# A new issue order on five engines in a fused attention and mixture-of-experts kernel

## The chip, the cores and the metric

One Trainium2 chip, all eight cores, each with four of the 32 sequences; the cores exchange nothing. The time is the device time of the slowest core in microseconds, as the median of the runs. A core has a TensorE (PE) for products, a VectorE (DVE), a ScalarE (ACT), a GpSimd (POOL) and SyncE (SP), which here only issues DMAs. Each engine runs its own instructions in their order and waits for the others by semaphores.

## What is computed

x has 32 sequences of 128 tokens of 128 features; the context has the same shape. Two residual steps:

```python
x = x + tanh(g_xattn) * attention(layernorm(x), ctx, ctx, mask, Wq, bq, ..., Wo, bo)   # 16 heads of 8
x = x + tanh(g_ffn) * ffn(layernorm(x))

def ffn(x):                       # each token split into 8 parts t of 16 features
    h = x @ Wm + bm
    w = softmax(t @ expert_emb)   # 16 experts, the best 2 kept
    eo = gelu(t @ W1[e] + b1[e]) @ W2[e] + b2[e]
    return (sum of the 2 chosen eo, weighted) @ Wo + bo
```

## The kernel before

A core's four sequences b are treated as two halves g of two sequences (256 tokens, `N`). The order of every engine is written out by hand: a list of calls at the end of each engine's block, each call a small function that waits for its semaphores and issues a few instructions. What stands later in the list of an engine waits behind what stands earlier.

**Front.** `k_proj`, `v_proj`, `x_turn` (transposes the normalised x of a half) and `q_proj` (L916 to L944) project a half. ScalarE takes the results out of PSUM (`keys`, `keys_high`, `queries`, `v_copy`, `x_copy`, `quads`). Copies of keys and queries with all but one head of a group of four set to zero, `k_diag` and `q_diag`, four for each half, are made by `keys_apart` and `queries_apart` on VectorE (L479, L486), GpSimd (L300) and ScalarE (L827, L849). For each sequence b and each i of four groups of heads, `peak_mask` and `peak_product` (L949, L970) form bf16 scores in one of two PSUM banks, and VectorE's `peak(b, i)` (L461) takes the row maxima. `max_turn(b)` transposes them, `shift(b)` spreads them, `score_masks`, `scores` (L1006) and `shifted` (L1016) form the exact scores minus the maxima in four banks, ScalarE's `exps(b, h)` (L796) exponentiates them, `values_sum` and `weights_sum` (both L1025) sum, `denominator` and `attended` (L504, L509) divide. `attn_out(g)` (L1048), `residual(g)`, `ln2_stats(g)`, `rstd` on GpSimd, `ln2(g)` and `x2_turn(g)` (L924) end a half's attention, `h_proj(g)` and `logits(g)` (L1064, L1072) start its experts.

**Experts.** h is split into three bf16 parts (`h_split` on ScalarE; `h_parts` and `low`, of half 0 on VectorE, of half 1 on GpSimd) and goes through DRAM (SP: three stores and a load) into the stacked operand `h_stk`; the first two parts of half 0 are stacked by TensorE instead (`first_stacks`, `ahead_copy`). W1 is split into three bf16 parts too: ScalarE rounds `w1_raw` to `w1_off` (L852), GpSimd adds to get `w1_left` (L323), ScalarE rounds that (L856), GpSimd adds to get `w1_stk` (L343). The loop has 32 units n: `first_product(n)` (L1141, two products into one of two pairs of banks), a gelu on ScalarE of 128x1024 (L896, five buffers `hid`), and for every second unit `second_product(k)` (L1158) into one of two banks. `behind(n)` puts the second half's chain and the gates between the units: `gates_turn(g)` (L1086) transposes a half's gate shares, `repeat_gates(k)` (L1105) repeats them over the rows. Output k leaves its bank with bias by ScalarE (`SCALAR_OUTPUTS`, after unit n) or VectorE (`biased`), up to k = 11, and is multiplied by its gates later (`gated_held`); from k = 12 `rep_copy` and `gated` do it. GpSimd adds pairs (`add_sides`, L385), `sum_experts` and the projections end the program.

The gates of a half are some twenty small steps on VectorE and GpSimd: `peak_logit`, `logits_shift`, `best_ranks`, `top_rank`, `chosen`, `leave_out`, `second_ties`, `second_ranks`, `both`, `kept` (L616), then `gate_shares` and `share_parts` on GpSimd (L392 to L404). On GpSimd `h_parts(1)` (L355 to L359) stands behind the shares of half 0. `first_product(16)`, the first of half 1, waits for the load of `h_stk` of half 1.

Eight products of zeros (`WARM_UP`) and three more (`WARM_ON`) run at the start, before data is there.

Of the kernel before, what the change touches and what calls it, by code (L numbers as in the profile page):

```python
# [1399 lines left out]
```

## Time and profile before

| | us |
|---|---|
| median of the runs shown | 96.14 (96.03 to 96.2, 3 runs) |
| the profiled execution, its own time | 96.35 |
| span of its slowest core (core 2) | 94.7 |
| spans of the eight cores | 93.0 to 94.7 |
| TensorE busy on core 2 | 81.6 (86%) |
| VectorE busy | 63.7 (67%) |
| ScalarE busy | 60.5 (64%) |
| GpSimd busy | 42.9 (45%) |

Digits are left out of tile names in the rows (w_raw is `w1_raw`, x is x0, x1 or x2 by context). A line number is that of the function that issues, and one line can serve several calls.

### The profile page before, as it was taken

The page shows a single profiled execution, that of the slowest core. Times are in us where ns is not written, and L with a number is a line of the kernel's source. Part 1 is how long each engine was busy: PE and PEld are TensorE (multiplying, and loading weights), DVE is VectorE, ACT ScalarE, POOL GpSimd, SP SyncE. Part 2 cuts the span into 40 slices and gives each one's busy share as a digit, 9 for nine tenths or more (in the row PEclk, how much of TensorE's full clock was granted, in tenths as well). Part 3 has the DMA queues.
Part 4 walks back from the last instruction along what each step waited for, and adds up shares of the span by engine and source line. Part 5 has one row for each costly group of instructions (what it writes and reads, how often), then busy time and mean ns, then how long its engine had stood idle before and what let it go on. Part 6 is the DMA issues. An engine that isn't in the chain of part 4 may idle for free.

```text
span 94.7 us, 2296 instructions; the slowest of 8 cores (93.0 to 94.7 us)
## 1 busy us (share of the span) xinstructions
PE 81.6 (86%) x705; PEld 36.1 (38%) x705; DVE 63.7 (67%) x135; ACT 60.5 (64%) x86; POOL 42.9 (45%) x58
## 2 busy tenths in 40 slices
PE   3985959999999979849959299989999999999980
PEld 1353515322746343537421133223333343334470
DVE  1248688894993797477068983899799555577840
ACT  3442964598840340387448679998989999988110
POOL 6930296550889327000002027852517899744100
PEclk9999999999999999995799999999999999999998
DMA  0969991000000000032400001125100000000002
GB/s 22 229 176 318 277 296 73 3 3 7 0 0 17 0 0 3 7 104 68 119 0 0 0 7 50 36 83 144 23 0 7 0 0 0 3 0 7 0 22 89
DMA packets 4801, 5.20 MB, mean 55 GB/s; under 512 B 326, under 2 KB 4022, under 8 KB 4662
## 3 DMA queue, kind: packets, MB, share of 16 engines
q1 hardware_dynamic: 4646, 4.85, 18.2%
...
q14 instruction: 5, 0.04, 0.2%
...
## 4 chain that ended last, share of the span: by engine, by line
PE 71%; DVE 12%; issue 8%; ACT 4%; DVEq 1%; ACTq 0%
PE psum L1158 15%; PE psum L1141 14%; PE psum L1025 8%; PE psum L949 7%; PE psum L1006 5%; PE psum L912 4%; PE psum L1105 4%; PE psum L970 3%; DVE rden L504 2%; DVE xn L451 2%; PE psum L1174 2%; DVE m_sb L461 2%; PE psum L924 2%; ACT hid L896 1%; PE psum L936 1%
## 5 line engine op out<-in xcount | busy, mean ns | idle before, releaser
L896 ACT ACTIVATE hid<-psum 128x1024 f32<-128x1024 f32 x32 | 31.4, 1025 | 5.5 <-PE psum L1141 5.4
L1141 PE MATMUL psum<-h_stk,w_stk 128*128 128x512 bf16 x64 | 19.3, 389 | 0.4 <-ACT hid L896 0.3
L1158 PE MATMUL psum<-hid,sb_e 128*32 128x512 f32 x128 | 17.0, 604 | 0.0
L461 DVE TENSOR_REDUCE m_sb<-psum 128x4 f32<-128x512 f32 x16 | 10.8, 688 | 3.3 <-PE psum L970 3.3
L289 POOL TENSOR_TENSOR rs<-ve,minus_half 128x2 f32<-128x2 f32 x4 | 2.8, 708 | 21.6 <-DVE ve L446 21.6
L796 ACT ACTIVATE prob<-psum 128x1024 f32<-128x1024 f32 x8 | 7.8, 1024 | 6.9 <-PE psum L1016 6.9
L1141 PEld LDWEIGHTS psum<-h_stk,w_stk 128*128 128x128 bf16 x64 | 4.8, 98 | 14.6 <-issue 14.0
L385 POOL TENSOR_TENSOR w_rep<-w_rep 128x512 f32<-128x512 f32 x7 | 8.8, 1279 | 3.4 <-DVE w_rep L655 2.7
L504 DVE RECIPROCAL rden<-psum 128x128 f32<-128x128 f32 x4 | 3.8, 958 | 5.5 <-PE psum L1025 5.5
L637 DVE TENSOR_TENSOR w_rep<-psum,prob 128x512 f32<-128x512 f32 x8 | 5.5, 687 | 2.4 <-PE psum L1105 2.4
L1105 PE MATMUL psum<-gT,repb 128*128 128x256 bf16 x32 | 6.1, 273 | 0.0
L949 PE MATMUL psum<-mask_qb,identb 128*128 128x512 bf16 x16 | 5.8, 380 | 0.3 <-DVE m_sb L461 0.2
L970 PE MATMUL psum<-k_diag,q_quads 128*128 128x512 bf16 x16 | 5.9, 380 | 0.0
L1025 PE MATMUL psum<-prob,v_blk 128*32 128x128 f32 x128 | 5.2, 311 | 0.4 <-issue 0.2
L817 ACT ACTIVATE q_quads<-psum,sb_a 32x256 bf16<-32x256 f32 x8 | 3.7, 466 | 2.6 <-PE psum L936 2.4
L949 PE MATMUL psum<-mask_kb,identb 128*128 128x512 bf16 x16 | 4.8, 379 | 0.5 <-ACT prob L796 0.3
L912 PE MATMUL psum<-warm 128*128 128x512 bf16 x8 | 3.6, 625 | 1.6 <-DVE warm L664 1.6
L924 PE MATMUL psum<-sb_b,xn 128*128 128x128 f32 x8 | 1.7, 288 | 3.7 <-DVE xn L451 3.7
L631 DVE TENSOR_SCALAR prob<-psum,sb_a 128x512 f32<-128x512 f32 x5 | 3.7, 743 | 1.6 <-PE psum L1158 1.6
L1025 PEld LDWEIGHTS psum<-prob,v_blk 128*32 128x32 f32 x128 | 3.9, 124 | 1.9 <-issue 1.8
L1105 PEld LDWEIGHTS psum<-gT,repb 128*128 128x128 bf16 x32 | 3.1, 98 | 3.8 <-issue 0.4
L1006 PE MATMUL psum<-q_diag,k_full 32*128 32x512 f32 x32 | 4.6, 640 | 0.0
...
## 6 DMA issues: line engine op xcount, KB each, us to landing
...
w_raw<-w SPq DMA_DIRECT2D x1, 512.0 KB, 9.2
sb_d<-pack_d SPq DMA_DIRECT2D x1, 384.0 KB, 8.5
...
h_stk<-h_scr SPq DMA_DIRECT2D x1, 384.0 KB, 4.3
...
```

The costliest lines, as they stand in the source:

```text
L385: nc.gpsimd.tensor_tensor(z[:, g, 0, f, :], z[:, g, 0, f, :], z[:, g, 1, f, :], ALU.add).then_inc(z_sum, 1)
L461: nc.vector.reduce_max(m_sb[:, b, i, 0:IN_QUAD], peak_bank[k % 2].rearrange("p (j n) -> p j n", n=S), AXX).then_inc(m_ready, 1)
L796: nc.scalar.activation(prob[:, b % PROB_BUFS, 2 * h:2 * h + 2, :].rearrange("p i n -> p (i n)"), psum[:, 2 * h:2 * h + 2, :].rearrange("p ...
L896: nc.scalar.activation(hid[:, n % HID_BUFS, :], psum[:, slot:slot + 2, :].rearrange("p k n -> p (k n)"), ACT.Gelu).then_inc(hid_sb, 1)
L912: mm(peak_bank[0], warm[:, 0:P], warm[:, :], start=True, stop=True)
L949: mm(dst[:, :], identb[:, :], mask_tile[:, b, :].unsqueeze(1).broadcast_to([P, IN_QUAD, S]), start=True, stop=False, skip_group_check=True)
L970: mm(peak_bank[k % 2], q_quads[:, g, i, first:first + S], k_diag[:, b, :, :].rearrange("p j n -> p (j n)"), start=False, stop=True, skip_g ...
L1006: mm(score_bank[i], k_full[rows, g, first:first + S], q_diag[rows, b, :, :].rearrange("p j n -> p (j n)"), start=False, stop=False, skip_g ...
L1025: last = mm(dst[c * 32:(c + 1) * 32, :], factor(c, j), prob[:, b % PROB_BUFS, c, j * S:(j + 1) * S], start=(j == 0), stop=(j == IN_QUAD - 1))
L1105: last = mm(rep_bank(k)[:, odd * N:(odd + 1) * N], repb[:, first:first + P], gT[:, g, pair, :], start=True, stop=True)
L1141: last = mm(bank[2 * (n % 2) + k], w1_stk[:, tile * P:(tile + 1) * P], h_stk[:, g, pair, :].rearrange("p f n -> p (f n)"), start=True, sto ...
L1158: last = mm(y_bank[k % 2][t * 32:(t + 1) * 32, :], at["w2"][:, tile * 32:(tile + 1) * 32], hid[:, slot, t % 2 * 2 * N:(t % 2 + 1) * 2 * N] ...
```

## The change

It puts calls of all the lists into another order and moves some copies to another engine. On TensorE the peaks of later sequences come behind the scores of earlier ones. The two roundings of W1 stand ahead of `exps(0)` and `exps(1)` on ScalarE, GpSimd's two sums with them. VectorE makes all four `k_diag` of half 1 (before two, ScalarE the others), three `q_diag` of half 0 and two of half 1 (before two and one); ScalarE makes one `q_diag` of half 0 (before one of half 1), GpSimd two of half 1 (before two of each half). In the loop the second half's `attn_out`, `x2_turn` and `h_proj` stand behind units 2, 6 and 7, the gate steps and outputs at other units. `keep_warm` adds five products of zeros, three ahead of `logits(0)` and two behind.

The diff, with indentation and unchanged lines cut:

```diff
-GATES_AT = (13, 23)
-REP_AT = {15 + k if k < FH else 16 + k: k for k in range(OUTPUTS)}
-SCALAR_OUTPUTS = {3: 0, 12: 4, 15: 6, 19: 8, 21: 9, 23: 10, 25: 11}
+GATES_AT = (12, 23)
+REP_AT = {14: (0, 1), 16: (2,), 17: (3,), 18: (4,), 20: (5, 6), 22: (7,), 25: (8, 9), 27: (10,), 28: (11,), 29: (12,), 30: (13, 14), 31: (15,)}
+SCALAR_OUTPUTS = {3: 0, 5: 1, 11: 4, 15: 5, 17: 7, 21: 8, 25: 11}
...
 values(0)
-queries_apart(0, (0, 1))
-values(1)
 pool.wait_ge(tanh_ready, 2)
 nc.gpsimd.tensor_scalar(tbo[:, :], at["bo"], tgx[:, 0:1], None, ALU.mult).then_inc(tb_ready, 1)
-queries_apart(1, (1, 2))
+values(1)
+queries_apart(1, (0,))
+pool.wait_ge(w1_off_ready, 1)
+nc.gpsimd.tensor_tensor(w1_left[:, :], w1_raw[:, :], w1_off[:, :], ALU.add).then_inc(w1_left_ready, 1)
+queries_apart(1, (2,))
+pool.wait_ge(w1_off_ready, 2)
+pool.wait_ge(w1_left_ready, 1)
+nc.gpsimd.tensor_tensor(w1_stk[:, :], w1_left[:, :], w1_off[:, :], ALU.add).then_inc(w1_ready, 1)
 pool.wait_ge(e_in, 16)
 nc.gpsimd.tensor_copy(pickb[:, :], at["pick"]).then_inc(pick_ready, 1)
-pool.wait_ge(w1_off_ready, 1)
-nc.gpsimd.tensor_tensor(w1_left[:, :], w1_raw[:, :], w1_off[:, :], ALU.add).then_inc(w1_left_ready, 1)
-pool.wait_ge(w1_left_ready, 1)
+pool.wait_ge(w1_ready, 1)
 pool.wait_ge(v_sb, HALVES)
 pool.wait_ge(tb_ready, 1)
 pool.wait_ge(pick_ready, 1)
...
 pool.wait_ge(tb_ready, 1)
 for g in range(HALVES):
     residual_bias(g, x2[:, g, :], x_of[g], tbo, xn_ready, xb_ready)
-pool.wait_ge(w1_off_ready, 2)
-nc.gpsimd.tensor_tensor(w1_stk[:, :], w1_left[:, :], w1_off[:, :], ALU.add).then_inc(w1_ready, 1)
 rstd(0, ve2, rs2, ln2_ve, ln2_rs)
...
 for g in range(HALVES):
     pool.wait_ge(tb_ready, 2)
     residual_bias(g, x2[:, g, :], x2[:, g, :], tbf, x2n_ready, x2b_ready)
+second_ranks(1)
 powers(1)
-second_ranks(1)
 both(1)
 kept(1)
 gate_shares(1)
...
 dve.wait_ge(x0_in, 16)
 stats(0, x_of[0], bn1, mv1, ve1, ln1_bn, ln1_mv, ln1_ve)
-keys_apart(0, (0, 1))
 norm1(0)
-keys_apart(0, (2,))
+keys_apart(0, (1, 2, 0))
 mask_bias(mask_qi, mask_qb, mq_in, mq_ready)
 keys_apart(0, (3,))
 dve.wait_ge(c_in, 16)
 stats(1, x_of[1], bn1, mv1, ve1, ln1_bn, ln1_mv, ln1_ve)
 mask_bias(mask_ki, mask_kb, mk_in, mk_ready)
 peak(0, 0)
+norm1(1)
 peak(0, 1)
-norm1(1)
 peak(0, 2)
+queries_apart(0, (0,))
+keys_apart(1, (0,))
+queries_apart(0, (1,))
 peak(0, 3)
-queries_apart(0, (2, 3))
+queries_apart(0, (2,))
+keys_apart(1, (2, 1))
+shift(0)
 peak(1, 0)
-keys_apart(1, (0,))
-shift(0)
 peak(1, 1)
-keys_apart(1, (1,))
+keys_apart(1, (3,))
 peak(1, 2)
+queries_apart(1, (1,))
 peak(1, 3)
 peak(2, 0)
 shift(1)
+queries_apart(1, (3,))
 peak(2, 1)
-peak(2, 2)
-queries_apart(1, (0,))
-peak(2, 3)
 denominator(0)
 attended(0)
-peak(3, 0)
+peak(2, 2)
+peak(2, 3)
 shift(2)
 denominator(1)
 attended(1)
+peak(3, 0)
 peak(3, 1)
 residual(0)
 ln2_stats(0)
...
 denominator(2)
 h_parts(0)
 low(0, h_part, h_left, h_mid, h_low)
+peak_logit(0, 1)
 attended(2)
-peak_logit(0, 1)
 logits_shift(0)
 ahead_copy()
 best_ranks(0)
 top_rank(0, 1)
+chosen(0, 1)
+gate_sum(0)
 denominator(3)
 attended(3)
-chosen(0, 1)
+leave_out(0)
+peak_logit(0, 2)
 residual(1)
 ln2_stats(1)
-leave_out(0)
-peak_logit(0, 2)
-gate_sum(0)
 second_ties(0)
+second_ranks(0)
 ln2(1)
-second_ranks(0)
+top_rank(0, 2)
 gate_inverse(0)
-top_rank(0, 2)
 chosen(0, 2)
 both(0)
 kept(0)
-biased(1)
 biased(2)
 peak_logit(1, 1)
 logits_shift(1)
 best_ranks(1)
 top_rank(1, 1)
-biased(3)
 gate_root(1)
 chosen(1, 1)
+leave_out(1)
+peak_logit(1, 2)
+biased(3)
+gates_copy(0)
+second_ties(1)
 gate_over(1)
-leave_out(1)
+gated_held(0)
+top_rank(1, 2)
 gate_rise(1)
-gates_copy(0)
-peak_logit(1, 2)
-biased(5)
-second_ties(1)
-gated_held(0)
 gated_held(1)
-top_rank(1, 2)
+chosen(1, 2)
+biased(6)
+gated_held(2)
+gated_held(3)
 gate_sum(1)
-chosen(1, 2)
-gated_held(2)
 gate_inverse(1)
-gated_held(3)
-biased(7)
-for k in range(4, FH):
-    gated_held(k)
+gated_held(4)
+gated_held(5)
+gated_held(6)
+biased(9)
+gated_held(7)
 gates_copy(1)
-for k in range(FH, HELD):
-    gated_held(k)
-for k in range(HELD, OUTPUTS):
-    rep_copy(k)
-    gated(k)
+biased(10)
+gated_held(8)
+gated_held(9)
+gated_held(10)
+gated_held(11)
+rep_copy(12)
+gated(12)
+rep_copy(13)
+rep_copy(14)
+gated(13)
+gated(14)
+rep_copy(15)
+gated(15)
 finish(1, x2[:, 0, :], fin_bank[SEQ][:, 0:N])
 for b in range(SEQ):
...
-def keys_apart(heads):
-    act.wait_ge(k_high, 2)
+def queries_apart(g, heads):
+    act.wait_ge(q_all, g + 1)
     for j in heads:
-        nc.scalar.activation(k_diag[:, SEQ:SEQS, j, :], k_bf[:, 1, :].rearrange("p (b n) -> p b n", n=S),
-                             ACT.Copy, scale=col(C_HEAD + j)).then_inc(diag_ready[1], 1)
+        nc.scalar.activation(q_diag[:, g * SEQ:(g + 1) * SEQ, j, :], q_full[:, g, :].rearrange("p (b n) -> p b n", n=S),
+                             ACT.Copy, scale=col(C_HEAD + j)).then_inc(q_diag_ready[g], 1)
+def h_split(g, source):
+    with_bias(g, h_part[:, g, 0, :], source, h_ps, C_BM, h_high)
+    nc.scalar.activation(hT[:, g, :], source[:, 0:N], ACT.Identity, bias=col(C_BM)).then_inc(h_full, 1)
 keys_high(0)
 keys(0)
+x_copy(0)
 v_copy(0)
-x_copy(0)
-quads(0, (0, 1))
+quads(0, (0,))
 queries(0)
-quads(0, (2, 3))
+quads(0, (1,))
+keys(1)
+quads(0, (2,))
+keys_high(1)
 v_copy(1)
-keys_high(1)
-keys(1)
+quads(0, (3,))
+queries_apart(0, (3,))
 x_copy(1)
-keys_apart((2, 3))
-quads(1, (0,))
+act.wait_ge(w1_in, 16)
+nc.scalar.activation(w1_off[:, :], w1_raw[:, :], ACT.Copy, scale=col(C_W1A)).then_inc(w1_off_ready, 1)
+quads(1, (0, 1))
 queries(1)
-quads(1, (1,))
+quads(1, (2,))
 exps(0, 0)
 exps(0, 1)
-quads(1, (2, 3))
-act.wait_ge(q_all, 2)
-nc.scalar.activation(q_diag[:, SEQ:SEQS, 3, :], q_full[:, 1, :].rearrange("p (b n) -> p b n", n=S),
-                     ACT.Copy, scale=col(C_HEAD + 3)).then_inc(q_diag_ready[1], 1)
-act.wait_ge(w1_in, 16)
-nc.scalar.activation(w1_off[:, :], w1_raw[:, :], ACT.Copy, scale=col(C_W1A)).then_inc(w1_off_ready, 1)
+quads(1, (3,))
+act.wait_ge(w1_left_ready, 1)
+nc.scalar.activation(w1_off[:, :], w1_left[:, :], ACT.Copy, scale=col(C_W1B)).then_inc(w1_off_ready, 1)
 exps(1, 0)
 exps(1, 1)
-act.wait_ge(w1_left_ready, 1)
-nc.scalar.activation(w1_off[:, :], w1_left[:, :], ACT.Copy, scale=col(C_W1B)).then_inc(w1_off_ready, 1)
-def h_split(g, source):
-    with_bias(g, h_part[:, g, 0, :], source, h_ps, C_BM, h_high)
-    nc.scalar.activation(hT[:, g, :], source[:, 0:N], ACT.Identity, bias=col(C_BM)).then_inc(h_full, 1)
 exps(2, 0)
 exps(2, 1)
 act.wait_ge(x2T_ps, 1)
...
 def behind(n):
-    if n == 5:
+    if n == 6:
         act.wait_ge(x2T_ps, 2)
         nc.scalar.copy(x2T[:, 1, :], turn_bank[:, 0:N]).then_inc(x2T_sb, 1)
     if n == 7:
+def keep_warm(count):
+    for _ in range(count):
+        mm(peak_bank[1], warm[:, 0:P], warm[:, :], start=True, stop=True)
...
 k_proj(0)
+x_turn(0)
 v_proj(0)
-x_turn(0)
 q_proj(0)
 peak_mask(0, 0)
+k_proj(1)
 peak_mask(0, 1)
+peak_product(0, 0)
 v_proj(1)
-peak_product(0, 0)
 peak_product(0, 1)
-k_proj(1)
 peak_mask(0, 2)
 peak_product(0, 2)
+x_turn(1)
+score_masks(0, 0)
 peak_mask(0, 3)
-x_turn(1)
+peak_mask(1, 0)
 peak_product(0, 3)
-score_masks(0, 0)
-peak_mask(1, 0)
+q_proj(1)
+peak_product(1, 0)
 score_masks(0, 1)
-peak_product(1, 0)
+peak_mask(1, 1)
 max_turn(0)
-peak_mask(1, 1)
-q_proj(1)
+scores(0)
 peak_product(1, 1)
+shifted(0)
 peak_mask(1, 2)
-scores(0)
 peak_product(1, 2)
-shifted(0)
 peak_mask(1, 3)
 peak_product(1, 3)
+score_masks(1, 0)
 peak_mask(2, 0)
+score_masks(1, 1)
 peak_product(2, 0)
-score_masks(1, 0)
 max_turn(1)
+scores(1)
+values_sum(0)
 peak_mask(2, 1)
-score_masks(1, 1)
+shifted(1)
 peak_product(2, 1)
+weights_sum(0)
 peak_mask(2, 2)
-scores(1)
+score_masks(2, 0)
 peak_mask(2, 3)
 peak_product(2, 2)
-shifted(1)
-values_sum(0)
+score_masks(2, 1)
 peak_product(2, 3)
-weights_sum(0)
-score_masks(2, 0)
+values_sum(1)
 peak_mask(3, 0)
-score_masks(2, 1)
+max_turn(2)
+weights_sum(1)
+peak_mask(3, 1)
+scores(2)
 peak_product(3, 0)
-max_turn(2)
-values_sum(1)
-peak_mask(3, 1)
-weights_sum(1)
-scores(2)
 peak_product(3, 1)
 shifted(2)
 attn_out(0)
 peak_mask(3, 2)
+peak_product(3, 2)
 peak_mask(3, 3)
 score_masks(3, 0)
-peak_product(3, 2)
 peak_product(3, 3)
+score_masks(3, 1)
 values_sum(2)
-score_masks(3, 1)
 max_turn(3)
 scores(3)
 x2_turn(0)
 weights_sum(2)
 h_proj(0)
 shifted(3)
+keep_warm(3)
 logits(0)
+keep_warm(2)
 first_stacks()
 values_sum(3)
 first_product(0)
...
-    if n == 1:
+    if n == 2:
         attn_out(1)
-    if n == 4:
+    if n == 6:
         x2_turn(1)
-    if n == 6:
+    if n == 7:
         h_proj(1)
     if n == 8:
         logits(1)
     if n in GATES_AT:
         gates_turn(GATES_AT.index(n))
-    if n in REP_AT:
-        repeat_gates(REP_AT[n])
+    for k in REP_AT.get(n, ()):
+        repeat_gates(k)
```

## Rows read from the trace of the kernel before

**Rows 1.** The cores: span and mean granted clock of two of the eight.
```profile
core 0: 93.1 us, clock 0.997
...
core 2: 94.7 us, clock 0.978
```

**Rows 2.** Windows of core 2: busy us of each engine, granted clock, DMA share, GB/s.
```profile
core 2: us, PE busy (x) PEld busy (x) DVE busy (x) ACT busy (x) POOL busy (x), PEclk, DMA share, GB/s
13.50:37.50 24.00, 22.97 (x257) 10.61 (x257) 18.74 (x35) 11.80 (x17) 14.64 (x17) 1.00 0.06 20
42.90:46.90 4.00, 4.00 (x65) 2.33 (x67) 1.58 (x4) 2.50 (x4) 0.00 (x0) 0.58 0.32 92
48.96:68.52 19.56, 17.32 (x110) 5.74 (x111) 15.56 (x36) 16.38 (x21) 8.56 (x14) 1.00 0.16 41
68.52:91.75 23.23, 23.23 (x188) 9.99 (x185) 15.85 (x27) 18.44 (x23) 12.88 (x14) 1.00 0.01 2
```

**Rows 3.** TensorE's timeline, core 2: start, us, line, operation, count, [idle before <-releaser].
```profile
13.58 0.41 PE L924 MATMUL psum<-sb_b,xn 128*128 128x128 f32 x2 [1.01 <-DVE xn L451]
...
17.07 1.14 PE L1006 MATMUL psum<-q_diag,k_full 32*128 32x512 f32 x8
...
28.04 1.08 PE L1025 MATMUL psum<-prob,v_blk 128*32 128x128 f32 x32 [0.20 <-DVE attnT L509]
...
37.53 0.42 PE L924 MATMUL psum<-sb_b,xn 128*128 128x128 f32 x2
...
40.89 0.68 PE L1072 MATMUL psum<-sb_e,hT 128*128 128x128 f32 x4 [0.96 <-ACT hT L861]
...
42.34 1.02 PE L1116 MATMUL psum<-h_part,pickb 128*96 128x256 bf16 x6 [0.78 <-DVE h_part L492]
...
48.96 0.68 PE L1048 MATMUL psum<-sb_d,attnT 128*128 128x128 f32 x4 [1.18 <-DVE attnT L509]
...
53.88 0.41 PE L924 MATMUL psum<-sb_b,xn 128*128 128x128 f32 x2 [1.84 <-DVE xn L451]
...
67.86 0.61 PE L1141 MATMUL psum<-h_stk,w_stk 128*128 128x512 bf16 x2
```

**Rows 4.** VectorE's timeline, core 2.
```profile
6.41 0.48 DVE L479 TENSOR_SCALAR k_diag<-k_bf,sb_a 128x256 bf16<-128x256 bf16 x2 [1.27 <-ACT k_bf L780]
...
17.92 0.35 DVE L479 TENSOR_SCALAR k_diag<-k_bf,sb_a 128x256 bf16<-128x256 bf16 x1
...
24.38 1.50 DVE L486 TENSOR_SCALAR q_diag<-q_full,sb_a 128x256 f32<-128x256 f32 x1
...
55.61 0.43 DVE L616 TENSOR_TENSOR share<-ex,picked 128x256 f32<-128x256 f32 x1 [0.17 <-DVE picked L609]
```

**Rows 5.** SP's queue in time, core 2: when loads are issued.
```profile
3.90 0.43 SPq L244 DMA_DIRECT2D w_raw<-w  x1
...
63.15 0.33 SPq L261 DMA_DIRECT2D h_stk<-h_scr  x1
```

**Rows 6.** DMA issues, core 2: KB, and us from issue to landing.
```profile
w_raw<-w SPq DMA_DIRECT2D x1, 512.0 KB, 9.2
...
h_stk<-h_scr SPq DMA_DIRECT2D x1, 384.0 KB, 4.3
```

**Rows 7.** ScalarE's timeline, core 2: the exponentials of sequences 0 and 1.
```profile
18.95 1.94 ACT L796 ACTIVATE prob<-psum 128x1024 f32<-128x1024 f32 x2 [0.91 <-PE psum L1016]
...
24.09 1.94 ACT L796 ACTIVATE prob<-psum 128x1024 f32<-128x1024 f32 x2 [0.64 <-PE psum L1016]
```

**Rows 8.** GpSimd's timeline, core 2.
```profile
17.71 1.82 POOL L300 TENSOR_SCALAR q_diag<-q_full,sb_a 128x256 f32<-128x256 f32 x2 [1.85 <-ACT q_full L780]
...
23.59 2.13 POOL L323 TENSOR_TENSOR w_left<-w_raw,w_off 128x1024 f32<-128x1024 f32 x1 [3.45 <-ACT w_off L852]
...
60.80 0.67 POOL L359 TENSOR_TENSOR h_part<-h_left,h_part 128x256 bf16<-128x256 f32 x1
```

**Rows 9.** TensorE's timeline on core 0, the turn of x2 and the second attention output.
```profile
37.43 0.42 PE L924 MATMUL psum<-sb_b,xn 128*128 128x128 f32 x2
...
47.38 0.68 PE L1048 MATMUL psum<-sb_d,attnT 128*128 128x128 f32 x4 [1.17 <-DVE attnT L509]
```

More of the change, by code:

```diff
@@ L821, in queries @@
                 with_bias(g, q_full[:, g, :], q_bank[g], q_ps, C_BQ, q_all)
-            def keys_apart(heads):
-                act.wait_ge(k_high, 2)
+            def queries_apart(g, heads):
+                act.wait_ge(q_all, g + 1)
                 for j in heads:
-                    nc.scalar.activation(k_diag[:, SEQ:SEQS, j, :], k_bf[:, 1, :].rearrange("p (b n) -> p b n", n=S),
-                                         ACT.Copy, scale=col(C_HEAD + j)).then_inc(diag_ready[1], 1)
-            keys_high(0)
-            keys(0)
-            v_copy(0)
-            x_copy(0)
-            quads(0, (0, 1))
-            queries(0)
-            quads(0, (2, 3))
-            v_copy(1)
-            keys_high(1)
-            keys(1)
-            x_copy(1)
-            keys_apart((2, 3))
-            quads(1, (0,))
-            queries(1)
-            quads(1, (1,))
-            exps(0, 0)
-            exps(0, 1)
-            quads(1, (2, 3))
-            act.wait_ge(q_all, 2)
-            nc.scalar.activation(q_diag[:, SEQ:SEQS, 3, :], q_full[:, 1, :].rearrange("p (b n) -> p b n", n=S),
-                                 ACT.Copy, scale=col(C_HEAD + 3)).then_inc(q_diag_ready[1], 1)
-            act.wait_ge(w1_in, 16)
-            nc.scalar.activation(w1_off[:, :], w1_raw[:, :], ACT.Copy, scale=col(C_W1A)).then_inc(w1_off_ready, 1)
-            exps(1, 0)
-            exps(1, 1)
-            act.wait_ge(w1_left_ready, 1)
-            nc.scalar.activation(w1_off[:, :], w1_left[:, :], ACT.Copy, scale=col(C_W1B)).then_inc(w1_off_ready, 1)
+                    nc.scalar.activation(q_diag[:, g * SEQ:(g + 1) * SEQ, j, :], q_full[:, g, :].rearrange("p (b n) -> p b n", n=S),
+                                         ACT.Copy, scale=col(C_HEAD + j)).then_inc(q_diag_ready[g], 1)
             def h_split(g, source):
@@ L861, in h_split @@
                 nc.scalar.activation(hT[:, g, :], source[:, 0:N], ACT.Identity, bias=col(C_BM)).then_inc(h_full, 1)
+            keys_high(0)
+            keys(0)
+            x_copy(0)
+            v_copy(0)
+            quads(0, (0,))
+            queries(0)
+            quads(0, (1,))
+            keys(1)
+            quads(0, (2,))
+            keys_high(1)
+            v_copy(1)
+            quads(0, (3,))
+            queries_apart(0, (3,))
+            x_copy(1)
+            act.wait_ge(w1_in, 16)
+            nc.scalar.activation(w1_off[:, :], w1_raw[:, :], ACT.Copy, scale=col(C_W1A)).then_inc(w1_off_ready, 1)
+            quads(1, (0, 1))
+            queries(1)
+            quads(1, (2,))
+            exps(0, 0)
+            exps(0, 1)
+            quads(1, (3,))
+            act.wait_ge(w1_left_ready, 1)
+            nc.scalar.activation(w1_off[:, :], w1_left[:, :], ACT.Copy, scale=col(C_W1B)).then_inc(w1_off_ready, 1)
+            exps(1, 0)
+            exps(1, 1)
             exps(2, 0)
```

## The prediction, before the result

> **What bounds the kernel now.** After the page's busy times I read the view of the cores, as the slowest sets the time: core 0 keeps a granted clock of 0.997 and ends 1.6 us before core 2, which has 0.978 [rows 1]. Then the windows of core 2, by stage [rows 2]. From 42.9 to 46.9 the mean clock is 0.58: mostly the 1.2 GHz level, and in the other stages 2.4. From 48.96 to 68.52 TensorE is busy 17.32 of 19.56 and ScalarE 16.38: neither is full, they wait for each other and for the second half's chain. From 68.52 TensorE is busy without a break to its last product at 91.75; order can win nothing there, so what earlier stages give arrives at the end undiminished. Up to 37.5 it is also busy 22.97 of 24.00, but that counts drains. By the distance from start to start (0.22 for a product of 512 bf16 columns, 1.07 for the eight of `scores`, 1.01 for the 32 of `values_sum` or `weights_sum`, each a little under its row's time) its work from `x_turn(1)` at 13.58 to `x2_turn(0)` at 37.53 is about 21.2 us of 23.95. Last, TensorE's timeline gives the places [rows 3]: it waits 0.96 for h, 0.78 ahead of `first_stacks`, 1.18 ahead of `attn_out(1)`, 1.84 ahead of `x2_turn(1)`.
>
> **Part 1, the front, to `x2_turn(0)`.** I follow the new order by hand with core 2's durations.
>
> `norm1(0)` no longer stands behind two key copies, for which VectorE sat idle 1.27 until 6.41 [rows 4]; it takes that idle time, and `q_proj(0)` comes some 0.6 earlier, now with `v_proj(0)` ahead of it. `norm1(1)` goes ahead of `peak(0,1)`, so `x_turn(1)` can start at 11.7 instead of 13.58. ScalarE is late next: with keys, `v_copy(1)`, `quads(0)` and its new `q_diag` ahead, `x_copy(1)` ends about 13.05.
>
> The W1 rounding moves to there. w1 is issued at 3.90 and lands 9.2 later, 13.1 [rows 5, 6]: ScalarE waits 0.1. Queued behind the rounding are `quads(1)` and `queries(1)`, which come at 14.3 to 15.6; `exps(0)` behind them waits for scores anyway. The second rounding waits for GpSimd's `w1_left` and has `exps(1)` behind it: it can start at 18.95, `exps(1)` at 22.6 (below), so it costs nothing while that cover of 2.5 lasts. `scores(0)` follows its last `q_diag`, now VectorE's, at 14.6; then `shift(0)` and `shifted(0)`, and `exps(0)` starts at 16.5 instead of 18.95 [rows 7].
>
> What is late next is VectorE. GpSimd runs a `q_diag` from 15.75 (after `queries(1)`) to 16.65, then `w1_left`, 2.13, to 18.8. VectorE comes to `queries_apart(1,(1,))` at 17.8. Before, the same operation fell into the same `w1_left` (23.59 to 25.72) and took 1.50, ending just behind it [rows 4, 8]. Cost between 0 and 1.1; I take an end at 18.95 (0.75 late), since the nearest row is the identical pair. Then `peak(1,3)` ends at 19.55, `max_turn(1)` at 19.7, `scores(1)` at 20.9, `values_sum(0)`, now ahead of `shifted(1)`, at 21.9, and `shifted(1)` at 22.4: `exps(1)` 22.6 instead of 24.09 [rows 7]. `weights_sum(0)` ends at 23.7, reciprocal and product take 1.4, and `values_sum(1)` starts at 25.4 instead of 28.04 [rows 3]: before, the long `q_diag` and a peak stood ahead of that reciprocal on VectorE. From there the steps to `x2_turn(0)` are as many as before with little moved, except that TensorE does not wait for attended rows: 35.1 instead of 37.53. **Minus 2.45.** Bounds: no gain at all, and 21.2 of work straight from 11.7, 32.9, a gain of 4.6.
>
> Of the other exchanged copies, VectorE takes two `k_diag` from ScalarE at 0.2 each and two `q_diag` from GpSimd at 0.4, in its waits for peaks. One matters: the fourth `k_diag(1)` reaches VectorE at 16.9, inside `w1_left`. No row has that pair. The nearest is a `k_diag` at 17.92 inside GpSimd's `q_diag` (17.71 to 19.53), which took 0.35 [rows 4, 8]. Bounds 0.2 and 1.9, the rest of `w1_left`; I take 0.35.
>
> The Trainium skill (SBUF — State Buffer, Who interferes with whom) says that a VectorE tensor-scalar copy in a two-port mode and a GpSimd instruction exclude each other for the whole instruction. The 1.50 us agrees with that, the 0.35 us does not; by that rule the fourth copy would wait as well.
>
> **Part 2, the zero products.** Five products of 512 columns, 1.1 us at 2.4 GHz and 2.2 at 1.2, stand in the waits of 0.96 and 0.78 [rows 3]. At the full level both groups (0.65, 0.43) fit and cost nothing; at half they overrun by 0.4 together. Core 0 kept its clock across the same gaps, core 2 lost it; with the gaps filled I expect every core to keep it. From `x2_turn(0)` to `attn_out(1)` core 0 took 9.95 and core 2 11.43 [rows 3, 9]. **Minus 1.45.** Bounds 0 and 1.5. The loop's first product then starts at 41.9, ScalarE's table load ends last and sets the first gelu, 42.6, and `attn_out(1)` starts at 45.1.
>
> **Part 3, the loop up to product 16.** `attn_out(1)` stands behind product 2 instead of 1, `x2_turn(1)` behind 6 instead of 4, `h_proj(1)` behind 7 instead of 6. So TensorE no longer sits 1.84 ahead of `x2_turn(1)` with ScalarE starving behind it: products 5 and 6 go first. In exchange some 0.7 ahead of `attn_out(1)` and 0.1 to 0.4 around each moved step stay. From the second gelu (44.1) to the sixteenth ScalarE has 15 gelus at 0.97 (two calls of that size take 1.94 [rows 7]), three outputs at some 0.6 and about 1.45 of copies and tanh: 17.8, to which I add 0.5 of waits. TensorE could start product 16 about 62.1 instead of 67.86 [rows 3].
>
> But a DMA is late there. Product 16 needs the second half's h_stk. Before, `kept(0)` ended at 56.04, `h_parts(1)`, behind the shares on GpSimd, at 61.47; the load was issued at 63.15 and landed 4.3 later, 67.45, only 0.4 ahead of product 16 [rows 3 to 6, 8]. Nothing shortens that 11.4. `kept(0)` itself moves to 51.3, 6.2 behind `attn_out(1)` instead of 7.08, because three gate steps now run ahead of `residual(1)`. Landing 62.7, product 16 at 62.75: a new wait of 0.6. That is 5.1 less than 67.86, so beyond the first two terms this part gives **minus 1.2**. Bounds: minus 1.8 with no wait for the DMA, and 0.
>
> **Tail.** From product 16 to the end TensorE took 23.89. One repeat product (0.22) is already done by then; the last repeat waits for `rep_copy(13)`, which now has `gated(12)` ahead of it on VectorE, 0.3. Gate turn, repeats and outputs are otherwise exchanged without a change in number (seven outputs on ScalarE, five on VectorE), and TensorE's work covers them. **Plus 0.05.**
>
> The sum on core 2: -2.45 - 1.45 - 1.2 + 0.05 = -5.05. On cores where the second input pack lands up to a microsecond later than on core 2 the front gains less, and such a core may then be the last: +0.4, my estimate. The profiled execution took 96.35 (0.2 above the median of 96.14), which gives 91.7, and for the median **91.5**.
>
> **The rivals.**
> A, the lock: the fourth `k_diag` waits for `w1_left` too. `peak(1,2)` then starts at 18.95, the `q_diag` follows, and `peak(1,3)` ends at 20.55 instead of 19.55: +1.0, 92.5. For it speaks the row of 1.50, against it that of 0.35. Chance 0.22. This is what the Trainium skill's rule gives.
> B, the zero products don't do what they say: some core still falls to 1.2 GHz. +1.45, 92.9. Against it: hardly a gap is left between 35 and 45. 0.13.
> C, TensorE's own work bounds the front, as 22.97 busy of 24.00 could mean [rows 2]: nothing is gained there, 93.9. Against it the count of 21.2. 0.07.
> D, slower: the 1.2 GHz level holds from `x2_turn(0)` on through the part of the loop that ScalarE sets, where TensorE has small gaps. Each us of TensorE's work there costs another one; it decides from 5.05 us of such work, and with 9 of it the time is 91.5 + 9 = 100.5. For it: the clock did fall at its beginning. Against it: it was 1.00 from 48.96 to 68.52 with larger gaps [rows 2]. 0.04.
>
> **How the numbers follow.** Forecast 0.52, no net effect 0.02, the rest as above. The range is 89.9 to 93.5: downward the `q_diag` not held (0.5), no wait for h_stk (0.6) and 0.5 more in the front; upward A and B, and nearly C. About 0.2% is what a measurement of this kernel can tell from no change. Faster 0.94, same 0.02, slower 0.04.
>
> **What would show it.** Right: the clock at its full level in every slice; `x2_turn(0)` near 35 and the loop's first product near 42; a `q_diag` of about 1.2 on VectorE inside `w1_left`; product 16 idle for 0.4 to 1 until the load of h_stk. Wrong: a `k_diag` of 1.9 (A), a clock of 0.5 between 35 and 47 (B), `x2_turn(0)` near 37 (C), or TensorE idle for over 1.5 on any one wait, which none of these has.

## The result, and the profile after

| | before | after |
|---|---|---|
| median of the runs, us | 96.15 (6 runs) | 95.46 (6 runs) |
| ratio after to before, 95% interval | | 0.9929 [0.9906, 0.9951] |
| span of the slowest core in the profile | 94.7 | 93.8 |

The kernel became 0.7 us faster; 4.65 were forecast, and 95.46 lies above the range. The profiled execution took 95.33; one of the six runs, of 97.38 with a core at a clock of 0.981, was in the slower state and is left out of the ratio. The cores (span, mean granted clock):

```profile
core 0: 93.8 us, clock 0.998
core 1: 93.5 us, clock 1.000
core 2: 93.4 us, clock 1.000
...
core 7: 92.5 us, clock 1.000
```

No core lost its clock here (core 2 had 0.978 [rows 1]), and yet the slowest span is only 0.9 shorter. TensorE's timeline on core 0, with the steps of [rows 3] and the waits ahead of them:

```profile
12.84 0.41 PE L935 MATMUL psum<-sb_b,xn 128*128 128x128 f32 x2 [0.58 <-DVE xn L452]
...
20.80 0.38 PE L960 MATMUL psum<-mask_qb,identb 128*128 128x512 bf16 x1 [1.00 <-DVE m_sb L462]
...
38.14 0.41 PE L935 MATMUL psum<-sb_b,xn 128*128 128x128 f32 x2
...
48.08 0.68 PE L1064 MATMUL psum<-sb_d,attnT 128*128 128x128 f32 x4 [0.73 <-DVE attnT L510]
...
53.12 0.41 PE L935 MATMUL psum<-sb_b,xn 128*128 128x128 f32 x2 [0.43 <-DVE xn L452]
...
66.75 0.38 PE L1157 MATMUL psum<-h_stk,w_stk 128*128 128x512 bf16 x1 [1.57 <-DMA h_stk<-h_scr]
...
85.16 0.38 PE L1121 MATMUL psum<-gT,repb 128*128 128x256 bf16 x2 [0.29 <-DVE w_rep L644]
...
90.49 0.61 PE L1216 MATMUL psum<-sb_e,attnT 128*128 128x128 f32 x4
```

`x_turn(1)` comes earlier than in [rows 3] (12.84, forecast 11.7), but `x2_turn(0)` at 38.14 later (forecast 35.1, before 37.53). From the one to the other it took 23.96 us before and 25.30 now; over the eight cores the means are 23.97 and 25.32, with under 0.2 between the cores. The first large wait stands at 20.80, 1.00 for a row maximum of VectorE. The last stands ahead of product 16: 1.57 for the load of h_stk; on the other cores it is 0.81 or more. VectorE and GpSimd in the front, core 0:

```profile
11.31 1.18 DVE L452 TENSOR_SCALAR xn<-sb_c,mv,rs 128x128 f32<-128x128 f32 x2
...
18.32 1.73 DVE L480 TENSOR_SCALAR k_diag<-k_bf,sb_a 128x256 bf16<-128x256 bf16 x1
...
20.57 0.44 DVE L487 TENSOR_SCALAR q_diag<-q_full,sb_a 128x256 f32<-128x256 f32 x1
...
23.13 0.99 DVE L487 TENSOR_SCALAR q_diag<-q_full,sb_a 128x256 f32<-128x256 f32 x1
```
```profile
11.34 0.72 POOL L311 TENSOR_TENSOR v_blk<-hT,sb_d 128x256 f32<-128x256 f32 x1 [0.33 <-DMA sb_d<-pack_d]
...
17.84 2.12 POOL L320 TENSOR_TENSOR w_left<-w_raw,w_off 128x1024 f32<-128x1024 f32 x1
19.95 0.92 POOL L300 TENSOR_SCALAR q_diag<-q_full,sb_a 128x256 f32<-128x256 f32 x1
21.84 2.13 POOL L324 TENSOR_TENSOR w_stk<-w_left,w_off 128x1024 bf16<-128x1024 f32 x1 [0.97 <-ACT w_off L871]
...
51.06 1.00 POOL L289 TENSOR_TENSOR rs<-ve,minus_half 128x2 f32<-128x2 f32 x1 [13.18 <-DVE ve L447]
```

Read the two together. The fourth `k_diag` starts inside `w_left` (17.84 to 19.96) and ends just behind it, 1.73 instead of 0.35 [rows 4], on every core 1.72 to 1.80 (with nothing beside it a `k_diag` takes 0.28); the peak behind it is the one that TensorE waits for at 20.80. This is rival A's delay. The last `q_diag` is held likewise by `w_stk`, and `norm1(1)` (11.31) by `v_blk`. But the `q_diag` at 20.57 starts inside GpSimd's own `q_diag` and takes 0.44, little more than the 0.34 that it takes alone. And far behind, the second half's `rstd` (`rs`, 51.06) takes 1.00.

The exponentials (ScalarE, core 0), against 18.95 and 24.09 in [rows 7]:

```profile
18.03 1.94 ACT L809 ACTIVATE prob<-psum 128x1024 f32<-128x1024 f32 x2 [0.76 <-PE psum L1032]
...
24.99 1.94 ACT L809 ACTIVATE prob<-psum 128x1024 f32<-128x1024 f32 x2 [3.35 <-PE psum L1032]
```

`exps(1)`, forecast for 22.6, comes later than before; ScalarE stands idle for 3.35.

### The profile page after: what moved, and what is told of

Read it like the earlier page. It is cut to its first block, busy times and chain, and to the rows that moved or that the text cites. A ratio compares the mean times of both kernels' runs of the same rounds, so it can differ in the third digit from the quotient of the medians.

```text
span 93.8 us, 2304 instructions; the slowest of 8 cores (92.5 to 93.8 us)
## 1 busy us (share of the span) xinstructions
PE 80.3 (86%) x701; PEld 35.0 (37%) x710; DVE 65.3 (70%) x139; ACT 59.9 (64%) x84; POOL 41.6 (44%) x56
## 3 DMA queue, kind: packets, MB, share of 16 engines
HBM read 3.98 MB, written 1.05 MB: 54 GB/s over the span
## 4 chain that ended last, share of the span: by engine, by line
PE 59%; DMA 10%; DVE 10%; issue 10%; POOL 7%; DVEq 1%; ACT 0%; POOLq 0%; SPq 0%; ACTq 0%
PE psum L1174 9%; PE psum L1041 9%; PE psum L960 8%; PE psum L1157 8%; DMA h_stk<-h_scr 5%; PE psum L1022 5%; DMA x_sb<-x 4%; PE psum L1121 3%; PE psum L981 3%; PE psum L1190 2%; POOL rs L289 2%; DMA h_scr<-h_part 2%; DVE xn L452 2%; PE psum L1032 1%; PE psum L935 1%
## 5 line engine op out<-in xcount | busy, mean ns | idle before, releaser
L1157 PE MATMUL psum<-h_stk,w_stk 128*128 128x512 bf16 x59 | 17.3, 381 | 2.3 <-DMA h_stk<-h_scr 1.6
L1121 PE MATMUL psum<-gT,repb 128*128 128x256 bf16 x32 | 5.4, 272 | 0.3 <-DVE w_rep L644 0.3
L981 PE MATMUL psum<-k_diag,q_quads 128*128 128x512 bf16 x13 | 4.9, 378 | 0.2 <-issue 0.2
L1041 PE MATMUL psum<-prob,sb_d 128*32 128x128 f32 x128 | 4.3, 276 | 0.3 <-issue 0.3
L638 DVE TENSOR_TENSOR w_rep<-psum,v_blk 128x512 f32<-128x512 f32 x4 | 2.7, 690 | 2.7 <-PE psum L1121 2.7
L1174 PEld LDWEIGHTS psum<-hid,sb_e 128*32 128x32 f32 x128 | 2.6, 108 | 5.0 <-issue 4.8
L1041 PE MATMUL psum<-prob,v_blk 128*32 128x128 f32 x128 | 4.3, 276 | 0.0
```

The lines of the kernel that those rows point to most:

```text
L638: nc.vector.tensor_tensor(gate_rows(z, k).rearrange("p f n -> p (f n)"), rep_bank(k)[:, :], held(k), ALU.mult).then_inc(rep_read, 1)
L981: mm(peak_bank[k % 2], q_quads[:, g, i, first:first + S], k_diag[:, b, :, :].rearrange("p j n -> p (j n)"), start=False, stop=True, skip_g ...
L1041: last = mm(dst[c * 32:(c + 1) * 32, :], factor(c, j), prob[:, b % PROB_BUFS, c, j * S:(j + 1) * S], start=(j == 0), stop=(j == IN_QUAD - 1))
L1121: last = mm(rep_bank(k)[:, odd * N:(odd + 1) * N], repb[:, first:first + P], gT[:, g, pair, :], start=True, stop=True)
L1157: last = mm(bank[2 * (n % 2) + k], w1_stk[:, tile * P:(tile + 1) * P], h_stk[:, g, pair, :].rearrange("p f n -> p (f n)"), start=True, sto ...
L1174: last = mm(y_bank[k % 2][t * 32:(t + 1) * 32, :], at["w2"][:, tile * 32:(tile + 1) * 32], hid[:, slot, t % 2 * 2 * N:(t % 2 + 1) * 2 * N] ...
```

## The experiments

All ratios are to the kernel before, run on the same chip beside them. "Front" is the time from `x_turn(1)` to `x2_turn(0)`, as the mean of the eight cores.

**e1, the fourth k_diag early.**

```diff
-keys_apart(1, (0,))
+keys_apart(1, (0, 3))
...
 peak(1, 1)
-keys_apart(1, (3,))
```

> The changed kernel with one call moved: the fourth k_diag of half 1 goes to VectorE's earlier slot beside the first, before w1_left begins. Theory (the port held by w1_left delays the front): this k_diag takes about 0.3 instead of 1.73, but the q_diag(1,1) behind it then falls into w1_left itself and is held to its end, so peak(1,3) comes only about 0.75 earlier; x2_turn(0) 0.5 to 0.8 earlier, the end as much: ratio to the kernel before about 0.985 to 0.988 instead of 0.993. Rival (TensorE's own work bounds the front, the 1.73 is in a gap): x2_turn(0) and the ratio unmoved, 0.993.

Measured: 0.9906 [0.9883, 0.9929], front 24.42. Holding the fourth copy cost the front 0.90, close to the 1.0 of rival A and more than the 0.5 to 0.8 expected. Little of it reached the end: product 16 now waits 1.53 for h_stk instead of 1.08 (means).

**e2, the second held copy moved too:** to behind `shift(1)`, together with e1.

```diff
 peak(1, 2)
-queries_apart(1, (1,))
...
 shift(1)
-queries_apart(1, (3,))
+queries_apart(1, (1, 3))
```

> The same, and q_diag(1,1) moved behind shift(1), next to q_diag(1,3), so that no VectorE copy falls into w1_left. Theory of the held port: peak(1,3) about 1.6 earlier, x2_turn(0) 1.2 to 1.6 earlier than in the changed kernel, ratio about 0.977 to 0.981; the two q_diag are then held by w1_stk, which costs nothing as VectorE waits there for a product. Rival (TensorE bounds the front): 0.993. If only the first copy matters, as in the run with one call moved.

Measured: 0.9898 [0.988, 0.9917], front 24.24, the wait at product 16 1.77. Of the 1.08 that both moves won in the front, 0.69 is given back there.

**e3, GpSimd splits the second half's h ahead of the shares of half 0.**

```diff
 gate_shares(0)
+h_parts(1)
 share_parts(0)
-h_parts(1)
```

> The changed kernel with GpSimd's h_parts(1) ahead of share_parts(0). Theory (what the loop gained is lost again in product 16's wait for the load of h_stk): the load lands about 2.2 earlier, the idle of 1.57 ahead of product 16 goes to under 0.2; the shares end 2.2 later, at about 60.8, just where gates_turn(0) needs them, 0.1 to 0.5 of new wait there; the end 1.0 to 1.4 earlier, ratio about 0.979 to 0.983. Rival (the loop is bound by ScalarE, the wait only hides another one): the idle goes, the end moves by under 0.3, ratio 0.990 to 0.993.

Measured: 0.984 [0.982, 0.986], 0.9 us under the change, just short of what was expected. TensorE on core 0 of this run:

```profile
65.33 0.38 PE L1157 MATMUL psum<-h_stk,w_stk 128*128 128x512 bf16 x1 [0.16 <-issue]
```

Product 16 no longer waits for h_stk on any core. The wait was on the path, with its whole size nearly.

**e4, the change without the zero products.** It leaves out only products of zeros that nothing reads.

```diff
-keep_warm(3)
 logits(0)
-keep_warm(2)
 first_stacks()
```

> The changed kernel without the five products of zeros. Theory (they keep the clock up): some cores show a granted clock of 0.5 for some 4 us around 43 to 47 again, a mean clock near 0.98, and spans 1.0 to 1.5 longer; ratio 1.003 to 1.010. Rival (the new order alone fills the gaps enough): every core at 0.99 or more, ratio 0.993.

Measured: 1.0041 [1.0025, 1.0058]; five cores at a mean clock of 0.981 to 0.982. In the whole change the zero products are worth 1.1 us.

**e5, e2 and e3 together.**

> The two earlier edits together: the fourth k_diag of the second half and its q_diag 1 out of GpSimd's long w_left, and the second half's h split ahead of the share split on GpSimd. Theory (the wait for the load of h_stk hid the front's gain; with the load early, TensorE and ScalarE carry it to the end): the gains add up, x_turn(1) to x2_turn(0) about 24.3, no wait for h_stk at product 16, and 94.58 - 0.75 = 93.8 us, ratio 0.976 (0.973 to 0.979). Rival (something else in the loop is due next, so that the front's gain is lost again): 94.4 to 94.6 us, ratio 0.982 to 0.984.

Measured: 0.9723 [0.9685, 0.9761], no wait for h_stk. The gains add up: what the front wins reaches the end once the load is early. Here the held copies moved to another hold. VectorE, then GpSimd, core 0:

```profile
21.70 2.56 DVE L487 TENSOR_SCALAR q_diag<-q_full,sb_a 128x256 f32<-128x256 f32 x2
```
```profile
21.31 2.13 POOL L324 TENSOR_TENSOR w_stk<-w_left,w_off 128x1024 bf16<-128x1024 f32 x1 [0.98 <-ACT w_off L869]
23.38 0.73 POOL L326 CAST pickb<-sb_e 128x576 bf16<-128x576 f32 x1
```

The first of the two copies would end with `w_stk` at 23.44; the pair ends at 24.26, just behind the cast (24.11), and so on all eight cores. (Behind them only VectorE's own queue waits.)

**e6, the two copies into GpSimd's TENSOR_SCALAR.** Against e5:

```diff
 peak(1, 3)
+queries_apart(1, (1, 3))
 peak(2, 0)
 shift(1)
-queries_apart(1, (1, 3))
```

> As the run with both edits, but VectorE makes q_diag 1 and 3 of the second half straight behind peak(1,3), where GpSimd is in its own q_diag, a TENSOR_SCALAR, and not behind shift(1), where GpSimd is in w_stk, a TENSOR_TENSOR, and the pair took 2.56. Theory (a GpSimd TENSOR_TENSOR holds VectorE's TENSOR_SCALAR copies, a GpSimd TENSOR_SCALAR does not): the pair takes 0.5 to 0.8, scores(1) come about 1 earlier, x_turn(1) to x2_turn(0) 23.2 to 23.8, ratio 0.968 to 0.973. Rival (every GpSimd instruction holds them): the pair ends only with GpSimd's q_diag, 1.0 to 1.5, and the ratio is that of the run with both edits or 0.003 better.

Measured: 0.97 [0.9681, 0.9719], front 24.18. VectorE and GpSimd, core 0:

```profile
19.06 0.83 DVE L487 TENSOR_SCALAR q_diag<-q_full,sb_a 128x256 f32<-128x256 f32 x2
```
```profile
19.22 0.97 POOL L300 TENSOR_SCALAR q_diag<-q_full,sb_a 128x256 f32<-128x256 f32 x1
```

Both copies end at 19.89, ahead of GpSimd's end at 20.19: they are not held to its end, though 0.83 is some 0.2 more than two take alone (0.34, the second 0.26 behind the first), and GpSimd's `q_diag` beside it takes 0.97 to 1.05 on the eight cores instead of 0.92. That part of the theory holds; its 23.2 to 23.8 for the front does not. I had taken the copies to be on the way to `scores(1)`, but they are of half 1, and sequence 1 is of half 0.

**e7, the kernel before with the zero products alone.**

```diff
+keep_warm(3)
 logits(0)
+keep_warm(2)
 first_stacks()
```

> The kernel before with the five zero products alone, in the same two waits for h and the logits. Theory (they alone keep the clock): granted clock 0.995 or more on every core, no core with 1.2 GHz between 37 and 47, x_turn(1) to x2_turn(0) unchanged at 23.96, ratio 0.986 to 0.991 (about 1.2 us). Rival (the clock was kept by the moved steps, not by the zero products): some cores still at 0.98 and the ratio 0.998 to 1.002.

Measured: 1.0002 [0.9986, 1.0017]. The rival's numbers came, but its reason doesn't hold either: the zero products do keep the clock where they stand. Windows of core 7 of this run (busy us of TensorE, its weight loads, VectorE, ScalarE, GpSimd; granted clock, DMA share, GB/s):

```profile
42.00:47.00 5.00, 3.83 (x75) 2.33 (x73) 3.29 (x8) 3.84 (x5) 0.00 (x0) 1.00 0.33 95
52.00:56.00 4.00, 4.00 (x16) 1.10 (x17) 2.39 (x6) 1.40 (x2) 1.50 (x3) 0.57 0.01 4
```

and TensorE's row ahead of the second window:

```profile
51.92 0.52 PE L924 MATMUL psum<-sb_b,xn 128*128 128x128 f32 x2 [1.84 <-DVE xn L451]
```

The clock is kept where the zero products stand, and falls to the 1.2 GHz level behind the next gap, the 1.84 ahead of `x2_turn(1)`, on cores 4 and 7 (the other six have the same order and keep it). Core 7 is then the slowest with 94.3, where the six that kept it end at 93.0 to 93.2. The kernel before shows the same on a core that I hadn't read, core 1:

```profile
42.00:46.00 4.00, 3.88 (x74) 2.34 (x73) 2.47 (x6) 2.84 (x5) 0.00 (x0) 1.00 0.41 121
52.00:56.00 4.00, 4.00 (x17) 1.57 (x18) 2.50 (x6) 2.05 (x3) 1.44 (x3) 0.66 0.02 4
```

**e8, the change with the front of the kernel before:** the edits of e7, and of the change's diff the hunks for what comes behind `x2_turn(0)`, among them

```diff
-if n == 1:
+if n == 2:
     attn_out(1)
-if n == 4:
+if n == 6:
     x2_turn(1)
-if n == 6:
+if n == 7:
     h_proj(1)
```

and the new gate steps, outputs and repeats (`GATES_AT`, `REP_AT`, `SCALAR_OUTPUTS`).

> The change with the order ahead of x2_turn(0) put back to that of the kernel before on all engines: zero products and the new loop and tail stay. Theory (the front's new order costs 0.5 and the loop's gain is lost in the wait for h_stk): x_turn(1) to x2_turn(0) 23.96, product 16 still waits 0.5 to 1.5 for the load of h_stk, and the time is 0.4 to 0.6 under the whole change, ratio 0.986 to 0.990, hardly different from the zero products alone. Rival 1 (the front costs nothing at the end, since the load of h_stk comes out the same): 0.992 to 0.994. Rival 2 (the loop's order does give 1 us or more once the front is not late): 0.980 or less.

Measured: 0.9805 [0.9788, 0.9822]. Rival 2, at its edge (0.980): without the new front the change is 1.9 us faster than before, although product 16 still waits for h_stk, 1.10 on average of the seven cores whose trace has the record. The new front makes the kernel 1.2 us slower. `x2_turn(0)` is 0.63 earlier here than in the change (means), and from there to `x2_turn(1)` the cores take 14.47 instead of 14.98. The second `rs` of GpSimd, core 0 of this run:

```profile
49.77 0.79 POOL L289 TENSOR_TENSOR rs<-ve,minus_half 128x2 f32<-128x2 f32 x1 [12.88 <-DVE ve L446]
```

It starts 1.79 behind `residual(1)` (after: 2.11) and takes 0.79 (1.00), with the same instructions ahead of it on VectorE from `residual(1)` on; together that is the 0.5.

**e9, shifted(1) straight behind scores(1)** on TensorE, as before; otherwise e6.

```diff
 scores(1)
+shifted(1)
 values_sum(0)
 peak_mask(2, 1)
-shifted(1)
```

> The run with q_diag 1 and 3 in GpSimd's TENSOR_SCALAR, and in TensorE's queue shifted(1) straight behind scores(1), as in the kernel before, and not behind values_sum(0) and a mask. Theory (what is left of the front's loss is this order: exps(1) stands idle 2.2 until shifted(1)): exps(1) start about 1.2 earlier, 21.8 on core 0, x_turn(1) to x2_turn(0) falls from 24.2 to 23.0 to 23.5, ratio 0.960 to 0.966. Rival (TensorE's own work sets the front's pace, so an order only moves waits): exps(1) earlier, x2_turn(0) 24.0 to 24.3 behind x_turn(1), ratio 0.969 to 0.972.

Measured: 0.9757 [0.9734, 0.978], worse than e6. `exps(1)` start 0.7 earlier (22.35 against 23.06 on core 0), and the front is 0.6 longer, 24.80, as `values_sum(0)` now stands behind the wait for that shift (22.46 instead of 21.23 on core 0). In this order the exponentials of sequence 1 do not set the front's pace; those of the other sequences were not moved.

**e10, two instructions more on GpSimd:** the change, with the cast `pickb` cut into three of 192 columns, some 25 us ahead of the second `rs`.

```diff
-nc.gpsimd.tensor_copy(pickb[:, :], at["pick"]).then_inc(pick_ready, 1)
+nc.gpsimd.tensor_copy(pickb[:, 0:192], at["pick"][:, 0:192]).then_inc(pick_ready, 1)
+nc.gpsimd.tensor_copy(pickb[:, 192:384], at["pick"][:, 192:384]).then_inc(pick_ready, 1)
+nc.gpsimd.tensor_copy(pickb[:, 384:576], at["pick"][:, 384:576]).then_inc(pick_ready, 1)
...
-wait_ge(pick_ready, 1)
+wait_ge(pick_ready, 3)
```

> The change with GpSimd's one cast pickb (576 columns) cut into three of 192: two instructions more in GpSimd's queue ahead of everything that follows, about as many as the two q_diag that the change took out there. Theory (the second rstd, 1.00 and 0.3 late in the change, 0.72 to 0.79 and prompt with the order of before, depends on its place in GpSimd's instruction stream): rs(1) 0.7 to 0.8, its start 1.8 instead of 2.11 behind residual(1), kept(0) 0.5 earlier, and the time 0.3 to 0.5 lower, ratio 0.988 to 0.990. Rival (it depends on what VectorE does beside it): rs(1) stays at 1.00 and 2.11, ratio 0.992 to 0.995.

Measured: 0.989 [0.9869, 0.9911], 0.4 us under the change. The second `rs`, core 0:

```profile
50.46 0.79 POOL L289 TENSOR_TENSOR rs<-ve,minus_half 128x2 f32<-128x2 f32 x1 [12.86 <-DVE ve L449]
```

It takes 0.79 and starts 1.78 to 1.79 behind `residual(1)` again, on every core; the front (25.30) is unchanged. VectorE's list is that of the change, so the price hangs on what stands ahead of the instruction in GpSimd's stream. The trace has a candidate for the reason: a DMA queue of the kind "instruction". Its row on core 0, in the change from 51.1 to 52.1, and in this run from 36 to 37 (loads, MB, share of the DMA engines):

```profile
q14 instruction: 1, 0.01, 3.5%
```
```profile
q14 instruction: 1, 0.01, 2.3%
```

It is the third of five loads in either run. In the change it falls into `rs` (51.06 to 52.06), here 14 us ahead of it, in front of GpSimd's long idle time. On cores 0 and 3, `rs` takes 0.97 to 1.00 in every run where such a load falls into it, and 0.72 to 0.79 in every run that has none within 3 us. No run moved the load alone, so that it is the cause is not shown.

**e11, the loop's order alone:** e8 with e4's edit.

> The kernel before with the new order of the loop and tail alone, no zero products and the front of before. Theory (neither zero products nor the loop's order keeps the clock alone: without the first it falls at 42 to 47, without the second at 52 to 56): several cores at a granted clock of 0.98 with the fall at 42 to 47, and the ratio 0.989 to 0.994, some 0.011 above that of the same kernel with the zero products, 0.9805. Rival (the loop's order alone keeps the clock, zero products give nothing): clock 0.995 or more on all cores, ratio 0.979 to 0.982.

Measured: 0.9899 [0.9864, 0.9935]. Windows of its core 1, as above:

```profile
42.00:47.00 5.00, 4.80 (x72) 3.34 (x72) 2.90 (x8) 2.93 (x5) 0.00 (x0) 0.66 0.34 98
52.00:56.00 4.00, 3.75 (x24) 0.90 (x16) 2.51 (x8) 4.00 (x7) 1.02 (x3) 1.00 0.00 0
```

The mirror image of e7: the clock is kept behind `x2_turn(1)`, whose gap the new order closes, and falls at 42 to 47, on three cores (mean 0.980 to 0.982).

**e12, e8 with e3's edit on GpSimd.**

> The kernel before with the zero products and the new loop and tail (0.9805), and on GpSimd the second half's h split ahead of the share split. Theory (product 16 there still waits 0.8 to 1.4 for the load of h_stk, and nothing else): no wait for h_stk at product 16, about 1.0 us less, ratio 0.968 to 0.972, as good as the best run with the new front, so that the new front gives nothing. Rival (ScalarE or the gates are due right behind that load): 0.976 to 0.980, and the new front is worth its 0.7 us.

Measured: 0.9701 [0.9667, 0.9736]; no wait for h_stk. It is as good as e6, so up to here the new front gives nothing.

**e13, e6 with e10's edit.**

> The best run with the new front (0.970: fourth k_diag early, q_diag 1 and 3 in GpSimd's TENSOR_SCALAR, h split first) and GpSimd's cast pickb in three. Theory (with the new front x2_turn(0) comes 0.77 earlier than with the old one, and the second rstd's place in GpSimd's stream takes 0.5 of it back ahead of x2_turn(1), which waits 0.42 for it; so the two fronts end alike): rs(1) 0.79 and 1.8 behind residual(1), no wait over 0.2 ahead of x2_turn(1), x2_turn(1) 14.5 instead of 14.97 behind x2_turn(0), 0.4 to 0.5 less, ratio 0.964 to 0.967. Rival (ScalarE or the gates set the loop's pace, so that nothing ahead of it counts): ratio 0.969 to 0.971, as without the cut.

Measured: 0.9663 [0.9649, 0.9678], 92.68 us, the best version found. TensorE, core 0:

```profile
51.15 0.41 PE L935 MATMUL psum<-sb_b,xn 128*128 128x128 f32 x2
```

No wait is left ahead of `x2_turn(1)`, 14.45 behind `x2_turn(0)` (e6: 14.98). `x2_turn(0)` comes 0.7 to 0.8 earlier in e6 and e13 than in e12; in e6 the later `rs` took 0.5 of that back.

## Why the prediction was wrong, step by step

**Part 1, the front: the step that failed.** "Minus 2.45" was plus 1.2 at the end (the change against e8). At `x2_turn(0)` it was plus 0.6, a miss of 3.0 (means): 1.1 from `x_turn(1)`, 1.1 from copies held by `w_left` and `w_stk`, 0.8 from the other steps; another 0.5 came behind it. One by one:
- "I take 0.35" for the fourth `k_diag` was the wrong one of two rows: 1.73, worth 0.90 of front (e1). Rival A had place and price, and 0.22 was too little. I took the row whose VectorE operation was the same, where the row whose GpSimd operation was the same (1.50) decided. The Trainium skill (SBUF — State Buffer, Who interferes with whom) says that VectorE's copies in a two-port mode and GpSimd lock each other out for a whole instruction. The trace agrees for GpSimd's TENSOR_TENSOR (1.73) and, by e5, its CAST; for its TENSOR_SCALAR it does not (0.35 before, 0.44 after, 0.83 for two in e6). By that difference both rows of before agree. What GpSimd's TENSOR_SCALAR does otherwise is not shown; its length is not what counts, as `v_blk` with 0.72 holds and `q_diag` with 0.92 does not.
- "x_turn(1) can start at 11.7": 12.45 on average, 0.8 earlier than before instead of 1.9. It starts some 0.35 behind the end of `norm1(1)`, and two things kept that late. First, `norm1(1)` was held by `v_blk`, a TENSOR_TENSOR, on six cores: 0.93 to 1.22, against 0.60 on the two where `v_blk` starts behind it. The trace of before has that pair on core 2 too, VectorE and then GpSimd:

```profile
11.97 1.26 DVE L451 TENSOR_SCALAR xn<-sb_c,mv,rs 128x128 f32<-128x128 f32 x2
```
```profile
11.97 0.72 POOL L311 TENSOR_TENSOR v_blk<-hT,sb_d 128x256 f32<-128x256 f32 x1 [1.72 <-DMA sb_d<-pack_d]
```

It was a second row for rival A, and I had not read it. Second, `q_proj(0)` did come 0.56 earlier on core 2 (8.11), but `stats(1)` then waited 1.43 for the second input pack, and `peak(0, 0)` behind it started at 10.72, as before (10.76). I had set aside 0.4 for a late pack on other cores; here core 2 was one of them.
- "The steps to `x2_turn(0)` are as many as before": with `w_left` and `w_stk` out of the copies' way (e6) the front still takes 24.18, against 23.97 before and a forecast of 23.4 (35.1 less 11.7). Two things were missing. One product of TensorE, `peak_mask(0, 3)`, 0.2, now stands behind `x_turn(1)`. And I followed VectorE and ScalarE from wait to wait, but in e9 earlier exponentials bought nothing. Beyond the 21.2 of work that I counted there is no large wait: by distances from start to start, less the work, I find some ten gaps of 0.1 to 0.4 on core 0 before and as many in e6, 2.8 us in all in both. An order that takes away waits of VectorE leaves those. Rival C, at 0.07, was nearer than the forecast, though it too had the front cost nothing. That the small gaps are what remains is read from the trace; no run here removed them.
- The second `rs` on GpSimd, behind `x2_turn(0)`, came 0.5 later by what stands ahead of it in the stream (e8, e10). Its row in the trace of before (0.72) doesn't show it.

**Part 2, the zero products: mechanism right, size nearly, condition missed.** In five of the six runs every core kept its clock. In the whole change they give 1.1 (e4; forecast 1.45, bounds 0 and 1.5), alone nothing (e7). "It was 1.00 from 48.96 to 68.52 with larger gaps" held for core 2 and not for core 1 of the same profile. The gain is that of the zero products and of the loop's order together: one gap each, and the slowest core needs both.

**Part 3, the loop: about right, but hidden.** With the old front, cores that keep the clock end at 93.0 on average in e7, at 92.1 in e8 and at 91.1 with the load early (e12). So the loop gives 1.0, and 1.9 with no wait; forecast were 1.2 and 1.8. On core 0 of the change `kept(0)` ends 6.68 behind `attn_out(1)` (forecast 6.2; in e8, with the prompt `rs`, 6.13), the load lands 11.6 behind that (11.4), and the new wait at product 16 is 1.1, in the change and in e8, instead of 0.6. But "nothing shortens that 11.4" was a statement on the change alone; two lines of GpSimd's list shorten it (e3).

**Tail.** From the start of product 16 to the end of TensorE's last product it takes 24.1 before on every core, and 24.35 to 24.58 after: plus 0.4 on average instead of 0.05. The last repeat does wait for `rep_copy(13)`, 0.29.

**The sum.** The zero products and the loop gave 1.9 us together, tail included (e8), where 2.6 were forecast; the front took 1.2 of them back, where it was to add 2.45. "What earlier stages give arrives at the end undiminished" did not hold while product 16 waited for the load: e1's 0.90 arrived as some 0.2 (the intervals overlap), and with the load early (e5 against e3) the 1.1 of e2 arrived as 1.1.
